# Local attention on one core: the sum of the rotated q moves from VectorE to GpSimd, and the second layer's rotary table gets a later start

**Trace summary.** How to read it: one execution, slowest core, us unless ns; L and a number is a source line. 1 busy time by engine, 2 the same in 40 slices (tenths; PEclk the granted TensorE clock), 3 DMA queues, 4 the chain that set the end, 5 groups by cost and what they waited for, 6 DMA issues and landing times.

```text
span 994.7 us, 17632 instructions
## 1 busy us (share of the span) xinstructions
PE 810.1 (81%) x4988; PEld 522.5 (53%) x4988; DVE 768.6 (77%) x2846; ACT 591.8 (59%) x1509; POOL 485.4 (49%) x372
## 2 busy tenths in 40 slices
PE   5666777878778787677868999998696899999887
PEld 3523455555455554456525666666243666666633
DVE  1839999999999999713358999997535999999643
ACT  4665555555555454436666887786524677877552
POOL 4003677767777777762034555554203455555200
PEclk9678999999999999979988999999899999999999
DMA  6600000000000000000000000000000000000001
GB/s 212 191 0 0 1 2 1 1 0 0 0 0 0 0 0 0 1 1 0 1 0 2 0 0 0 0 0 1 0 1 0 2 0 0 0 0 1 1 1 42
DMA packets 17691, 11.55 MB, mean 12 GB/s; under 512 B 6082, under 2 KB 16748, under 8 KB 17516
## 3 DMA queue, kind: packets, MB, share of 16 engines
q1 hardware_dynamic: 15932, 11.02, 3.6%
q10 hardware_dynamic: 1712, 0.01, 0.1%
HBM read 9.98 MB, written 1.05 MB: 11 GB/s over the span
## 4 chain that ended last, share of the span: by engine, by line
PE 36%; DVE 26%; ACT 21%; issue 14%; POOL 1%; DVEq 1%; DMA 0%; ACTq 0%; SPq 0%; POOLq 0%
PE PS L883 25%; DVE arena L1439 12%; ACT arena L808 9%; PE PS L1163 4%; ACT arena L671 4%; DVE nmx L1565 3%; PE PS L887 3%; DVE arena L1533 2%; DVE cand L1421 2%; PE PS L1130 2%; ACT arena L821 1%; ACT rstd L564 1%; DVE PS L1425 1%; ACT rstd L567 1%; DVE arena L1535 1%
## 5 line engine op out<-in xcount | busy, mean ns | idle before, releaser
L671 ACT COPY arena<-PS 128x512 f32<-128x512 f32 x256 | 131.7, 599 | 141.3 <-PE PS L883 141.3
L426 POOL TENSOR_TENSOR arena<-arena 128x1024 f32<-128x1024 f32 x64 | 150.9, 2358 | 110.4 <-DVE arena L1439 110.4
L883 PE MATMUL PS<-ZA,ZB 64*128 64x512 f32 x512 | 130.1, 623 | 81.2 <-DVE arena L1439 54.6
L1439 DVE SCALAR_TENSOR_TENSOR arena<-PS,thr,arena 128x1024 f32<-128x1024 f32 x128 | 158.4, 1279 | 24.5 <-ACT arena L671 21.7
L482 POOL TENSOR_TENSOR arena<-arena 128x512 f32<-128x512 f32 x64 | 64.6, 1009 | 129.9 <-ACT arena L785 127.2
L808 ACT ACTIVATE arena<-PS,nmx 128x192 f32<-128x192 f32 x256 | 103.7, 430 | 35.4 <-DVE nmx L1565 35.4
L883 PEld LDWEIGHTS PS<-ZA,ZB 64*128 64x128 f32 x512 | 50.0, 188 | 121.2 <-issue 121.1
L488 POOL TENSOR_TENSOR arena<-arena,rr 128x512 f32<-128x512 f32 x32 | 52.6, 1643 | 87.4 <-ACT rr L798 87.4
L426 POOL TENSOR_TENSOR rotL<-arena 128x1024 f32<-128x1024 f32 x32 | 75.4, 2357 | 2.8
L883 PE MATMUL PS<-wqkv_s,hc 128*128 128x512 f32 (+1 forms) x160 | 68.7, 542 | 7.9 <-ACT hc L750 2.8
L1582 DVE TENSOR_SCALAR arena<-arena,rinv 128x192 f32<-128x192 f32 x256 | 68.0, 329 | 1.1
(11 more groups left out here) (203 smaller groups left out, 1897.1 us busy)
## 6 DMA issues: line engine op xcount, KB each, us to landing
rot_s<-in_rotary SPq DMA_DIRECT2D x1, 2048.0 KB
wqkv_s<-in_L_ffn_wqkv SPq DMA_DIRECT2D x1, 1536.0 KB
x_tok<-in_L_attn_x SPq DMA_DIRECT2D x4, 256.0 KB, 3.6
rotL<-in_L_ffn_wq SPq DMA_DIRECT2D x1, 1024.0 KB, 8.0
out<-x_tok SPq DMA_DIRECT2D x4, 256.0 KB, 2.3
wmod_s<-in_L_wmod SPq DMA_DIRECT2D x2, 384.0 KB, 5.8
w_s<-in_L_ffn_w SPq DMA_DIRECT2D x1, 682.0 KB
arena<-in_L_ffn_expert_down SPq DMA_DIRECT2D x1, 512.0 KB, 9.9
```

The lines of the kernel that those rows point to most:

```text
L426: nc.gpsimd.tensor_tensor(out, a, b, ALU.add).then_inc(added_ready, 1)
L671: A.copy(head_s[2 * p + j][:, n * CH:(n + 1) * CH], bank(2 * j + n)).then_inc(pair_ready, 1)
L883: return nc.tensor.matmul(o, w, m, start=start, stop=stop)
L1439: V.scalar_tensor_tensor(out=head_s[h], in0=PS[:, 2 * j * CH:2 * (j + 1) * CH], scalar=thr[:, u, h:h + 1], in1=head_s[h], op0=ALU.is_ge, o ...
```

**Old kernel.**

| what | value |
|---|---|
| median of three runs | 997.95 us (996.42 to 1002.12) |
| the profiled execution: time / span | 996.41 us / 994.7 us |
| mean granted TensorE clock | 0.957 |
| PE busy | 810.1 us (81%) |
| VectorE (DVE) busy | 768.6 us (77%) |
| ScalarE (ACT) busy | 591.8 us (59%) |
| GpSimd (POOL) busy | 485.4 us (49%) |
| chain that ended last, by engine | PE 36%, DVE 26%, ACT 21%, issue 14%, POOL 1% |

**Computes.**

```python
def rotary_xpos(q, k):
    # cos, sin and scale depend on the position alone
    q = q * cos * scale + rotate_half(q) * sin * scale
    k = k * cos / scale + rotate_half(k) * sin / scale
    return (q, k)

def _layer(x, wqkv, qs, ksc, wo, lg, lb, w1, b1, w2, b2):
    h = shift_token(x)
    q, k, v = split(h @ wqkv)            # and to heads
    q = l2norm(q) * qs
    k = l2norm(k) * ksc
    q, k = rotary_xpos(q, k)
    o = local_attention(q, k, v)         # windows of 64 tokens, each with the one before
    x = x + o @ wo
    h = shift_token(x)
    mu, var = h.mean(-1), h.var(-1)
    h = (h - mu) / jnp.sqrt(var + 1e-05) * lg + lb
    a, g = split(h @ w1 + b1)
    return x + (a * gelu(g)) @ w2 + b2

for l in range(2):
    x = _layer(x, ...)
```

**Patch.** GpSimd takes over the sum of the q parts (`add_q`, ahead of `add_k`), VectorE loses it (`add_parts`), and the table of the second layer waits, besides its old wait, until VectorE has written all four products of the norm between attention and feed-forward of the first layer.

```diff
             for l in range(LAYERS):
                 if l:
                     pool.wait_ge(rot1_ready, START + NT * l)
+                    pool.wait_ge(nrm_ready, START + (5 + l) * NC)
                 rotary_table(l)
+
+                def add_q(t):
+                    pool.wait_ge(rot0_ready, t + (START + 1))
+                    v = ra[:, 0:INNER]
+                    nc.gpsimd.tensor_tensor(v, v, rb[:, 0:INNER], ALU.add).then_inc(ra_ready, 1)
...
                 halve_squares(base)
+                add_q(base)
                 add_k(base)
                 scale_k(base)
...
                     if left >= 2:
                         halve_squares(t + 2)
+                        add_q(t + 2)
                         add_k(t + 2)
                         scale_k(t + 2)
...
-                def add_parts(t):
-                    dve.wait_ge(rot1_ready, t + (START + 1))
-                    V.tensor_tensor(ra[:, 0:INNER], ra[:, 0:INNER], rb[:, 0:INNER], ALU.add).then_inc(ra_ready, 1)
...
                     if left >= 1:
                         maxima(t + 1, 0)
                         maxima(t + 1, 1)
                     if left >= 2:
-                        add_parts(t + 2)
                         sum_squares(t + 2)
                     if left >= 1:
                         inverses(t + 1, 0)
```

More of the change, by code:

```diff
@@ L517, in _ @@
                 halve_squares(base + 1)
+                add_q(base + 1)
                 add_k(base + 1)
@@ L1589, in _ @@
                 rotate(base, 0)
-                add_parts(base)
                 sum_squares(base)
@@ L1603, in _ @@
                 inverses(base, 1)
-                add_parts(base + 1)
                 normalise(base, 1)
```

**Forecast.** The prediction took the exponentials and TensorE's order to set the 10.91 us tile period, unchanged by the moved sum. The later table's 7.9 us off 997.95 gave 990.05, about 990.0 us, between 986.5 and 993.0.

**After the run.** Slower: a run takes 1.0% more time than it did.

| | before | after |
|---|---|---|
| median | 997.95 us | 1009.11 us (1007.13 to 1010.38, 5 runs) |
| ratio of the runs | | 1.0104, 95% interval 1.0085 to 1.0122 |
| span of the profiled execution | 994.7 us | 1007.4 us |
| DVE busy | 768.6 us | 765.8 us |
| POOL busy | 485.4 us | 518.1 us |

The account below looks back on a forecast made before the run.

Parts of the forecast that it names:

- The late table gives back 7.92 us between the layers: Between first-layer attention and feed-forward: the stretch takes 21.25 us, against 13.33 without a table; the later table removes 7.92 us.
- The table then runs beside the feed-forward and holds nobody: First layer's feed-forward: the table runs from about 709 to 718 us while VectorE reads PSUM, done before the second layer rotates.
- the ring that sets the period: Inside a layer: waits through ScalarE's exponentials, TensorE and VectorE repeat every 10.91 us; the sum of q parts lies outside.
- the loop changes by 0: Tiles inside a layer: GpSimd's 2.93 us idle fits a sum of about 1 to 1.3 us; 0 for the loop.
- The 1.67 us that VectorE was to save: VectorE's sum of q parts in each tile: taking its 1.67 us away leaves VectorE idle sooner, without changing the period.
- the forecast sum: Whole kernel: 997.95 us less 7.9 us from the later table gives 990.05, about 990.0 us.
- The strongest slower case: Every tile: GpSimd's added sum delays scaled k; 0.3 us over 32 tiles gives 999.7 us; slower by over 0.5%: chance 0.03.
- The stretched normalise: VectorE's normalise in each tile: stretched, it joins GpSimd's added 1.3 us sum in delaying scaled k, by 0.3 or 0.5 us.

**Why the prediction was wrong.**

The forecast was 990.0 us; the kernel took 1009.11 us, against 997.95 us before.

**The cause.** Moving the sum of q to GpSimd pushed GpSimd's sum of k, 1.28 us long, to the moment at which VectorE wants its guard (a maximum over 128x16 elements) and its first softmax normalise. VectorE was held there, and its second normalise then came some 0.16 us later against GpSimd's next work. Its last product, 0.32 us of work, started 0.02 to 0.06 us behind GpSimd's scaling of k instead of 0.11 to 0.14 us ahead of it, and took 1.10 to 1.14 us, until GpSimd was done. TensorE's transposes of the softmax waited 0.56 us for it, and the tiles repeated every 11.70 us instead of 10.91. Over both layers the loops grew by 9.2 + 10.0 = 19.2 us (1.1 of it is TensorE at half clock in one tile), against a gain of 9.4 us between the layers. The same loss shows against the kernel with the later table alone, 990.99 us: 18.1 us. Three runs show that it is this and not the load of GpSimd: with GpSimd's scaling made to wait for that product, and all else as changed, the kernel took 987.81 us; with the guard of 0.17 us left out it took 988.92 us; and the kernel before, with three tiny products added on VectorE and nothing on GpSimd, took 1020.73 us and 11.73 us per tile.

The traces show the rule behind it: of two such instructions the one that starts first runs, the other lasts until the first is done. VectorE's last product took 0.31 to 0.32 us when it started 0.04 to 0.14 us ahead of GpSimd's scaling, and 1.10 to 1.14 us when it started 0.02 to 0.11 us behind. GpSimd's scaling, in turn, took 1.67 us or more in the first case and 1.04 to 1.10 in the second. The Trainium skill, "SBUF — State Buffer", section "Who interferes with whom", says the same: the two engines share one pair of ports, "Whoever issues first gets the shared pair for the whole instruction", and a VectorE `tensor_scalar` is among those that can want it, when its operands allow a mode that uses both of VectorE's ports. The trace agrees, but within 0.03 us the recorded starts don't tell the order: guards that started 0.02 to 0.05 us behind the sum of k were held, yet two that started 0.02 and 0.03 us behind ran in 0.14 us.

Point by point:

- *The late table gives back 7.92 us between the layers.* Right: with the later table alone, the stretch up to the norm's third product shrank by 7.93 us, and the kernel took 990.99 us, against 999.12 for the kernel before beside it. The changed kernel shows 9.4 us between the layers. The other 1.5 us are TensorE's clock: 0.83 of full speed on average in the first 10 us of the feed-forward before, and also with the table alone, but 1.00 in the changed kernel, whose stretch at half clock stood in the last tile of the first layer and cost 1.1 us there.
- *The table then runs beside the feed-forward and holds nobody.* Right: 8.85 us from 721.60, and VectorE's products in the feed-forward, which read PSUM, took 0.74 to 0.75 us each, with the table beside them or not.
- *The sum of q isn't in the ring that sets the period.* True of the kernel before, and the wrong question. That ring, the loop of waits that repeats with each tile, ran from the exponentials through ScalarE's copy, TensorE and VectorE back to the exponentials, and the softmax products were only some 0.16 us short of it: counted from the start of TensorE's projection of the weighed values, the last product ended at 2.10 us instead of 1.15, and those 0.95 us cost 0.79. With an end at 1.30 us, in the kernel whose scaling of k waits, the tiles still repeated every 10.90 us.
- *GpSimd sat idle for 2.93 us before it scaled k, so one more sum fits, and the loop changes by 0.* This is the step that failed. The sum fitted in GpSimd's time: its scaling of k still started as soon as its factors were there, with 1.71 us of idle time left. But that idle time was also the time in which nothing held VectorE. The 0 was 0.79 us per tile. The 1.67 us that VectorE was to save were not all work either: where GpSimd did nothing beside it, the sum of q took 0.66 us. The rest was GpSimd's sum of k holding VectorE, and that hold moved on to the guard. With the near miss taken away (by the wait, by leaving out the guard, or by doing the sum of q ahead of GpSimd's folds of the squares) the tiles repeated every 10.90 to 10.91 us and the kernel took 987.81, 988.92 and 989.30 us, so the rest of the forecast sum held.
- *The strongest slower case: scaled k comes later in every tile, by 0.3 us, 999.7 us.* The stretched normalise named there was the right place, the path was not: scaled k wasn't late. It was done 1.99 us behind the start of that projection, against 2.63 before; and when it was made late, 2.80 us, with the scaling waiting for the softmax, the kernel took 987.81 us. The transposed softmax was late. The price was taken as a stretch in proportion, where it is a whole instruction of the other engine or nothing.

**What to carry to other kernels.**

Before work goes to GpSimd, lay its instructions beside VectorE's by start times, not by busy shares: what counts is which of VectorE's instructions will start while GpSimd runs, and what then stands behind them up to the next GpSimd instruction. Be wary of a duration read from one tile: compare it with the shortest of its line, as a part of it may be a hold that will land on the next instruction. Look for near misses already in the kernel: a VectorE instruction that starts a tenth of a microsecond ahead of a GpSimd one is a step of a whole GpSimd instruction, waiting for the next harmless edit. A change in two parts needs its parts timed alone; here a gain of 0.9% lay under a loss of 1.9%, and one wait on a semaphore kept the gain.

**What the runs showed of the hardware.**

- An engine that is held shows it as duration, not as idle time: 7.51 us for a copy of 0.41, 1.28 us for a maximum of 0.17, 1.10 us for a product of 0.32. What gives it away is the same instruction with two lengths, and an end just behind GpSimd's (by 0.28, 0.03 and 0.12 us in these three).
- The step is sharp. Added work of 0.07 us per tile ahead of it cost nothing (998.50 us), 0.24 us cost 0.82 us per tile (1020.73 us).
- VectorE's sum of the squares along the row (128x16 from 128x256), which in the changed kernel ran wholly beside GpSimd's sum of q in nearly every tile, took 0.39 to 0.42 us there and before: not every VectorE instruction is held. The same section of "SBUF — State Buffer" in the Trainium skill has it that `tensor_reduce` never contends on this chip; the trace agrees.
- TensorE's granted clock in the 10 us after the norm was 0.83 in two kernels and 1.00 in the changed one, with the same matmuls in that place; it was worth 1.7 us on the first eight matmuls of the feed-forward. In the changed kernel the stretch at half clock (0.50, 693.30 to 696.70 us) lay one tile sooner. A gain in one stretch can so be a loss moved to another: only sums over both can be compared. What decides where it falls stays open.
